# A conditioned attention layer and a GRU: waits exchanged at a step's first product, setup reordered, W_hh's load and the x1 tiles changed

### Which function is being tuned?

```python
# layer 0: attention with a conditioned RMS norm, residual over it
scale, shift = jnp.split(cond[:, None] @ W_emb + b_emb, 2, axis=-1)
xn = rms_norm(x, g_norm) * (1.0 + scale) + shift
q, k, v = heads(xn @ W_qkv)
q, k = rms_norm(q, g_q), rms_norm(k, g_k)
o = softmax(q @ k.T * 32 ** -0.5) @ v
x1 = x + o + o @ W_out
# layer 1: a GRU over the 256 rows of x1, residual over it
h = cond
for t in range(256):
    gi, gh = x1[:, t] @ W_ih + b_ih, h @ W_hh + b_hh
    r, z = sigmoid(gi_r + gh_r), sigmoid(gi_z + gh_z)
    n = tanh(gi_n + r * gh_n)
    h = (1 - z) * n + z * h
    out[:, t] = x1[:, t] + h
```

### Which lines change?

Five things change. (1) At a step's first product the wait for the transposed h comes ahead of the wait for the seed. (2) In the setup x is loaded and transposed first; W_emb is loaded and multiplied by chunks; Pool runs its rsqrts ahead of adding the identity to W_out, and VectorE takes one of the two first low parts of x; W_qkv's low parts are made by chunks, and a first projection runs its products with them last; the order of the first turns, of the transposes of batch 1 and of the copy of W_out's high part moves; the bank of one transpose is 4 instead of 6. (3) W_hh is loaded in eight transfers to all 128 partitions, before in eight to 32 partitions each. (4) The tiles of the residual and of x1 are two each, one for each half batch. (5) The second half of batch 14 is stored by blocks later, behind the transfers of the first x1.

```diff
-        xres = sb("xres", [128, D])
-        x1s = sb("x1s", [128, D])
+        xres0 = sb("xres", [128, D])
+        x1s0 = sb("x1s0", [128, D])
...
+        x1s = [x1s0, sb("x1s1", [128, D])]
+        xres = [xres0, sb("xres1", [128, D])]
...
             def load_residual(b, i):
-                if i:
-                    emptied(sp, ("out", b, 0))
-                elif b:
-                    emptied(sp, ("out", b - 1, 1))
-                sp.dma_start(xres, x[b, 128 * i:128 * i + 128, :]).then_inc(s_xr, 16)
+                if b:
+                    emptied(sp, ("out", b - 1, i))
+                sp.dma_start(xres[i], x[b, 128 * i:128 * i + 128, :]).then_inc(s_xr[i], 16)
...
+            load_x(0)
             sp.dma_start(cnat, cond).then_inc(s_lcd, 16)
-            sp.dma_start(wemb, W_emb.rearrange("(c p) n -> p c n", p=128)).then_inc(s_lwe, 16)
-            load_x(0)
+            for c in range(KC):
+                sp.dma_start(wemb[:, c, :], W_emb[128 * c:128 * c + 128, :]).then_inc(s_lwe[c], 16)
...
-                    for j in range(4):
-                        w = W_hh[128 * j:128 * j + 128, :].rearrange("(c f) n -> f c n", c=KC)
-                        sp.dma_start(whh[32 * j:32 * j + 32, :, 0:D], w[:, :, 2 * D:3 * D]).then_inc(s_lwh, 16)
-                        sp.dma_start(whh[32 * j:32 * j + 32, :, D:3 * D], w[:, :, 0:2 * D]).then_inc(s_lwh, 16)
+
+                    for c in range(KC):
+                        w = W_hh.rearrange("(j c f) n -> c j f n", j=4, c=KC)[c]
+                        sp.dma_start(whh[:, c, 0:D], w[:, :, 2 * D:3 * D]).then_inc(s_lwh, 16)
+                        sp.dma_start(whh[:, c, D:3 * D], w[:, :, 0:2 * D]).then_inc(s_lwh, 16)
                 if b:
                     store_x1(b - 1, 1)
-                load_residual(b, 0)
-                if b:
+                    load_residual(b, 1)
+                if b and b < NB - 1:
                     store_blocks(b - 1, 1)
             store_x1(NB - 1, 0)
-            load_residual(NB - 1, 1)
             load_x1(0)
             store_blocks(NB - 1, 0)
             sp.wait_ge(s_bz, 9)
             for j in range(4):
                 load_gx(0, j)
-            for tt in range(1, 3):
-                for a in range(4):
-                    load_blocks(tt, a)
+            for a in range(4):
+                load_blocks(1, a)
+
+            store_blocks(NB - 2, 1)
+            for a in range(4):
+                load_blocks(2, a)
...
                 if b:
-                    pe.wait_ge(s_xlo, 2 * b + 2)
-                for c in range(KC):
-                    if b == 0 and c < 3:
-
-                        pe.wait_ge(s_xlo, 1 if c < 2 else 2)
-                        pe.wait_ge(s_wsd, (3, 1 if c == 0 else 2, 4)[g])
...
+                    pe.wait_ge(s_xlo, 2 * b + 1)
+                if b:
+                    terms = [(c, xp, wp) for c in range(KC) for xp, wp in ((xh, wqh), (xl, wqh), (xh, wql))]
+                else:
+
+                    terms = [(c, xp, wqh) for c in range(KC) for xp in (xh, xl)] + [(c, xh, wql) for c in range(KC)]
+                for k, (c, xp, wp) in enumerate(terms):
+                    if k == 9 and between:
+                        between()
+                    if b == 0 and xp is xl and c in (0, 2):
+                        pe.wait_ge((s_xlo, s_xl0)[c // 2], 1)
+                    if b == 0 and k == 0:
+                        pe.wait_ge(s_xh, 1)
+                        pe.wait_ge(s_ws, (2, 1, 3)[g])
+                    elif b == 0 and k == 4:
+                        pe.wait_ge(s_xh, 2)
+                    elif b == 0 and wp is wql:
+                        pe.wait_ge(s_wsd, (KC, 0, 2 * KC)[g] + c + 1)
+                    last = pe.matmul(pB, xp[e2][:, c, m], wp[:, c, n], start=(k == 0), stop=(k == 3 * KC - 1))
...
                     if (q, c) == (0, 0):
+
+                        pe.wait_ge(s_hc, 2 * t if t else 1)
                         if t:
                             pe.wait_ge(s_sd, 2 * t - 1)
                         else:
                             pe.wait_ge(s_lwh, 128)
-                        pe.wait_ge(s_hc, 2 * t if t else 1)
...
             def out_sum(b, i):
                 v.wait_ge(s_op, 2 * b + i + 1)
-                v.wait_ge(s_xr, 16 * (2 * b + i + 1))
-                if i:
-                    v.wait_ge(s_xo[0], 16 * (b + 1))
-                    v.wait_ge(s_xb[0], 64 * (b + 1))
-                elif b:
-                    v.wait_ge(s_xo[1], 16 * b)
-                    v.wait_ge(s_xb[1], 64 * b)
-                v.tensor_tensor(x1s, ps[:, BANK["out", b, i], :], xres, ALU.add).then_inc(s_ev[BANK["out", b, i]], 1)
+                v.wait_ge(s_xr[i], 16 * (b + 1))
+                if b:
+                    v.wait_ge(s_xo[i], 16 * b)
+                    v.wait_ge(s_xb[i], 64 * b)
+                v.tensor_tensor(x1s[i], ps[:, BANK["out", b, i], :], xres[i], ALU.add).then_inc(s_ev[BANK["out", b, i]], 1)
...
             rsqrt_x(0)
             x_low(0, 0)
-            x_low(0, 1)
+            rsqrt_x(1)
+            rsqrt(0, 0, 1)
+            rsqrt(0, 1, 1)
+            rsqrt(0, 0, 0)
             g_.wait_ge(s_lwo, 16)
             for c in range(KC):
                 w = wout[:, c, 128 * c:128 * c + 128]
                 g_.tensor_tensor(w, w, ident, ALU.add).then_inc(s_wi, 1)
-            rsqrt_x(1)
-            rsqrt(0, 0, 1)
-            rsqrt(0, 1, 1)
-            rsqrt(0, 0, 0)
```

More of the change, by code:

```diff
@@ L52 @@
     PASS += [("recips", _p)] + [_x for _slot in slots(_p) for _x in _slot if _x]
-BANK = {p: 6 if p[0] in ("project", "out") or p == ("rows", 1, 1) else 7 for p in PASS}
+BANK = {p: 6 if p[0] in ("project", "out") else 4 if p == ("rows", 1, 1) else 7 for p in PASS}
 EMPTIED = {}
@@ L201, in sem @@
             return ctx.enter_context(nc.semaphore(name))
-        s_x, s_xr, s_lcd, s_lc, s_lwe, s_lwo, s_bl = (
-            sem(n) for n in ("x", "xres", "cond", "consts", "wemb", "wout", "biases"))
+        s_x, s_lcd, s_lc, s_lwo, s_bl = (sem(n) for n in ("x", "cond", "consts", "wout", "biases"))
+        s_xr = [sem("xres0"), sem("xres1")]
+        s_lwe = [sem(f"wemb{c}") for c in range(KC)]
         s_lw = {g: sem(f"wqkv{g}") for g in range(3)}
@@ L210, in cond_resid_kernel @@
                              "wq_low", "wo_high", "wo_low", "bias_sum"))
-        s_ssx, s_rx, s_xs, s_xT, s_xn, s_xh, s_xlo = (
-            sem(n) for n in ("x_squares", "x_rsqrt", "x_scaled", "x_turned", "x_affine", "x_high", "x_low"))
+        s_ssx, s_rx, s_xs, s_xT, s_xn, s_xh, s_xlo, s_xl0 = (
+            sem(n) for n in ("x_squares", "x_rsqrt", "x_scaled", "x_turned", "x_affine", "x_high", "x_low", "x_low_first"))
         s_qkv, s_sq, s_red, s_rq, s_nrm, s_qT, s_v = (
@@ L220, in cond_resid_kernel @@
                              "pv", "o", "o_high", "o_low", "out_proj"))
-        s_ev = {6: sem("bank6_empty"), 7: sem("bank7_empty")}
+        s_ev = {k: sem(f"bank{k}_empty") for k in (4, 6, 7)}
         s_qk0 = [sem("q_kept0"), sem("k_kept0")]
@@ L254, in load_residual @@
             def load_residual(b, i):
-                if i:
-                    emptied(sp, ("out", b, 0))
-                elif b:
-                    emptied(sp, ("out", b - 1, 1))
-                sp.dma_start(xres, x[b, 128 * i:128 * i + 128, :]).then_inc(s_xr, 16)
+                if b:
+                    emptied(sp, ("out", b - 1, i))
+                sp.dma_start(xres[i], x[b, 128 * i:128 * i + 128, :]).then_inc(s_xr[i], 16)
             def store_x1(b, i):
                 emptied(sp, ("out", b, i))
-                sp.dma_start(xscr[128 * i:128 * i + 128, b, :], x1s).then_inc(s_xo[i], 16)
+                sp.dma_start(xscr[128 * i:128 * i + 128, b, :], x1s[i]).then_inc(s_xo[i], 16)
             def store_blocks(b, i):
@@ L269, in store_blocks @@
                     sp.dma_start(xblk[128 * i:128 * i + 128, b, 128 * a:128 * a + 128].rearrange("t (c k) -> t c k", c=KC),
-                                 x1s.rearrange("p (c a k) -> p a c k", c=KC, a=4)[:, a]).then_inc(s_xb[i], 16)
+                                 x1s[i].rearrange("p (c a k) -> p a c k", c=KC, a=4)[:, a]).then_inc(s_xb[i], 16)
             def load_x1(tt):
@@ L326, in _ @@
                 if b == 1:
-                    sp.wait_ge(s_wsd, 4)
+                    sp.wait_ge(s_wsd, 3 * KC)
                     sp.wait_ge(s_ss, 1)
@@ L334, in _ @@
                     store_x1(b - 1, 0)
-                    load_residual(b - 1, 1)
+                    load_residual(b, 0)
                     store_blocks(b - 1, 0)
+                else:
+                    load_residual(0, 0)
+                    load_residual(0, 1)
                 if b == NB - 1:
@@ L440, in project @@
                 if b:
-                    pe.wait_ge(s_xlo, 2 * b + 2)
-                for c in range(KC):
-                    if b == 0 and c < 3:
-                        pe.wait_ge(s_xlo, 1 if c < 2 else 2)
```

(73 more changed lines are left out.)

### Where does the old version spend its time?

The page is one execution under the profiler, slowest core; times in us unless marked ns, Lnnn a source line. Parts: engine busy times, 40 slices in busy tenths (PEclk is TensorE's granted clock), DMA queues, the critical chain, the costliest instruction groups (busy, mean ns, idle before and its releaser), DMA issues.

```text
span 1764.4 us, 68344 instructions
## 1 busy us (share of the span) xinstructions
PE 1710.8 (97%) x28717; PEld 1398.3 (79%) x28717; DVE 1128.0 (64%) x4047; ACT 978.9 (55%) x3584; POOL 394.3 (22%) x481
## 2 busy tenths in 40 slices
PE   6899999999999998999999999999999999999986
PEld 4688888888888886588888888888888888888875
DVE  4677677667776676366666666666666666666654
ACT  3777777777777766044444444444444444444444
POOL 4533333333433433011111111111111111111111
PEclk9999999999999999899999999999999999999999
DMA  6032222211121215542333333323333233332320
GB/s 220 2 120 60 50 55 59 51 49 50 49 49 49 49 49 117 121 82 71 78 80 79 77 74 78 81 74 80 78 78 79 73 78 78 82 80 67 72 66 14
DMA packets 211498, 127.77 MB, mean 72 GB/s; under 512 B 79004, under 2 KB 193384, under 8 KB 211192
## 3 DMA queue, kind: packets, MB, share of 16 engines
q1 hardware_dynamic: 211192, 123.40, 28.5%
HBM read 73.01 MB, written 50.33 MB: 70 GB/s over the span
## 4 chain that ended last, share of the span: by engine, by line
PE 93%; DVE 1%; POOL 1%; issue 1%; DMA 1%; ACT 1%; SPq 0%; POOLq 0%; DVEq 0%
PE ps L663 38%; PE ps L635 19%; PE ps L450 14%; PE ps L496 7%; PE ps L532 5%; PE ps L477 4%; PE ps L511 3%; PE ps L458 2%; PE ps L432 1%; PE ps L519 1%; POOL rq L1168 1%; DMA wemb<-in_L_cond_W_emb_dram 0%; DMA xblk<-x1s 0%; DVE v L903 0%; DMA wout<-in_L_cond_W_out_dram 0%
## 5 line engine op out<-in xcount | busy, mean ns | idle before, releaser
L663 PE MATMUL ps<-whh,hT 128*32 128x192 f32 x16384 | 718.8, 327 | 17.4 <-DVE hT L929 17.4
L663 PEld LDWEIGHTS ps<-whh,hT 128*32 128x32 f32 x16384 | 603.5, 109 | 125.2 <-issue 75.9
L1115 ACT ACTIVATE v<-ps 128x128 f32<-128x128 f32 x512 | 139.6, 273 | 458.7 <-PE ps L663 458.7
L635 PE MATMUL ps<-wih,x1T 128*32 128x256 f32 x6144 | 385.4, 381 | 1.0 <-ACT x1T L1025 0.7
L1229 POOL TENSOR_TENSOR outG<-hG,GI 128x128 f32<-128x128 f32 x256 | 116.6, 456 | 943.9 <-DVE hG L922 943.9
L903 DVE SCALAR_TENSOR_TENSOR v<-v,ps 128x64 f32<-128x64 f32 x512 | 112.6, 220 | 293.9 <-ACT v L1115 293.9
L635 PEld LDWEIGHTS ps<-wih,x1T 128*32 128x32 f32 x6144 | 239.7, 110 | 70.5 <-issue 3.9
L1007 ACT ACTIVATE P<-ps,nmx 128x256 f32<-128x256 f32 x512 | 236.4, 482 | 1.9 <-DVE nmx L721 1.9
L1123 ACT ACTIVATE v<-v 128x64 f32<-128x64 f32 x512 | 131.5, 257 | 106.3 <-DVE v L908 106.3
L1168 POOL TENSOR_TENSOR rq<-msq,mh 128x16 f32<-128x16 f32 x64 | 185.6, 2899 | 5.5 <-POOL msq L1164 0.2
L721 DVE TENSOR_REDUCE nmx<-ps 128x4 f32<-128x1024 f32 x128 | 156.2, 1221 | 29.5 <-PE ps L477 29.5
(11 more groups left out here) (95 smaller groups left out, 1962.4 us busy)
## 6 DMA issues: line engine op xcount, KB each, us to landing
gscr<-nat SPq DMA_DIRECT2D x96, 256.0 KB, 2.7
GI<-gscr SPq DMA_DIRECT2D x128, 192.0 KB, 3.7
xb<-in_x_dram SPq DMA_DIRECT2D x16, 512.0 KB, 3.4
xres<-in_x_dram SPq DMA_DIRECT2D x32, 256.0 KB, 3.0
xscr<-x1s SPq DMA_DIRECT2D x32, 256.0 KB, 2.0
xblk<-x1s SPq DMA_DIRECT2D x128, 64.0 KB, 2.6
GI<-xscr SPq DMA_DIRECT2D x128, 64.0 KB, 2.7
out_dram<-outG SPq DMA_DIRECT2D x128, 64.0 KB, 2.9
```

The lines of the kernel that those rows point to most:

```text
L635: last = pe.matmul(F[G % 2][q, n], x1T[:, tt % 2, j, c, :], wih[:, c, g * D + 256 * half:g * D + 256 * half + 256], start=(c == 0), stop=( ...
L663: last = pe.matmul(ps[32 * j:32 * j + 32, q, 0:192], hT[:, 32 * c:32 * c + 32], whg[:, c, :, 128 * j + 64 * q:128 * j + 64 * q + 64], star ...
L1115: s.activation(v_rz[:, q, :], ps[:, q, 64:192], ACT.Tanh, scale=0.5).then_inc(s_tr, 1)
```

### What were the times without the change?

| | before |
|---|---|
| median of 3 runs | 1762.25 us |
| profiled execution, its own time | 1766.31 us |
| its span | 1764.4 us |
| mean granted TensorE clock | 0.993 |
| TensorE busy | 1710.8 us (97%) |
| VectorE busy | 1128.0 us (64%) |
| ScalarE busy | 978.9 us (55%) |
| Pool busy | 394.3 us (22%) |
| products of h with W_hh, 16384 records | 718.8 us |
| products of x1 with W_ih in that stage, 6144 records | 385.4 us |
| TensorE idle before the products of h | 17.4 us |

### What did the forecast say?

TensorE was taken to set the end almost everywhere, except in the recurrence, where a chain releases it. 1762.25 - 15 - 7 - 4 gave about 1736 us, set at 1739 for moved stalls, between 1728 and 1757 us.

### What happened to the run time?

The edit hardly moved the run time (-0.37%).

| | before | after |
|---|---|---|
| median | 1765.11 us (6 runs, 1761.26 to 1766.19) | 1757.72 us (6 runs, 1756.11 to 1759.35) |
| ratio, 95% interval | | 0.9963, 0.995 to 0.9976 |
| span of the profiled execution | 1764.4 us | 1757.2 us |
| first step of the recurrence begins | 742.99 us | 753.44 us |
| from there to the end of the span | 1021.4 us | 1003.8 us |

The change is 7.4 us faster, 0.4%. That is the rest of two large amounts: the recurrence is 17.6 us shorter, and it begins 10.5 us later.

The account below looks back on a forecast made before the run.

Parts of the forecast that it names:

- stalls that move: Whole kernel: what moved stalls give back puts the likeliest time at 1739 us, a little above the summed 1736 us.
- The waits at a step's first product: Recurrence: with the late wait first, about 0.06 us goes from each of 255 steps, 15 us.
- The passage to the recurrence: Before the recurrence: VectorE's 6.06 us wait for stored blocks goes, x1's chain starts earlier, the clock falls less; 7 us.
- The setup: Setup: rsqrts first on Pool, x transposed earlier, products with W's low parts last, against TensorE's 3.15 us stall; 4 us.
- The other side: Recurrence: dispatching the load behind the late wait costs another 0.06 us a step, giving 1773 us; chance of slower 0.08.

### Why was the prediction wrong?

The main cause of the small gain is W_hh's new load. It moves at 103 GB/s instead of about 200, x1's store and reload queue behind it, and TensorE stands 16.17 us ahead of the recurrence. With the load put back alone the kernel took 1738.72 us instead of 1757.72: 19 us, of which some 2 us can be scatter of the setup. In the profiles of the changed kernel and of one that differs from it only in that each transfer of W_hh is cut into four of 32 partitions, the recurrence begins at 753.44 and at 735.25 us, 18.2 us apart. With the new load alone in the kernel before, it took 1780.91 us against 1764.78, 16 us slower. The forecast was 1739 us between 1728 and 1757, the measured median is 1757.72. That the kernel with the old load came out at 1739 is in part luck: the exchanged waits and the second tiles gave 25.3 us where 22 were forecast, the setup about 1 where 4 were, the forecast had 3 us added for stalls that move, and the kernel before took 2.5 us more than the time it started from.

Point by point:

- **The waits at a step's first product, forecast at 15 us.** The prediction said that the late wait, placed second of two, costs about 0.06 us a step. That was right, and nearly so in size. With them exchanged alone the kernel was 16.9 us faster. The weight load follows the transposed h by 0.05 us instead of 0.11, the first product by 0.05 instead of 0.15, and a step lasts 3.89 us instead of 3.97. It was also right to count the steps that carry pieces of a later projection: from 761 us on they come 3.90 us apart, before 3.97. That the second wait is taken ahead of the load and the first with it is a reading that no run shows by itself.
- **The passage to the recurrence, forecast at 7 us for the second tiles and the later store of blocks.** The size was right for these two edits: put back as before, beside W_hh's old load, they cost 8.4 us (1747.07 against 1738.72). But the failed step is here, in "so the chain over the stored and reloaded x1 starts some 6 us earlier". The x1 tile was indeed written 3.5 us earlier in the profile, yet the first product on the reloaded x1 began 11.3 us later (725.18 against 713.90), since the queue that x1's store and reload run in was filled by W_hh for longer: the store took 13.54 us to land, with the old load about 2.0 us. The clock did not fall less either; it was granted at 0.50 from 715 to 725 us, while TensorE stood, and the first 192 products with W_ih took 12.20 us, before 13.00, with the old load 10.57. The prediction gave the new form of W_hh's load no term at all, neither in the sum nor among the ways to the other side. No row of the kernel before gives the new form's rate. But its trace showed that a term was needed: the old load ran at a DMA share of 1.03 and 197 GB/s just ahead of the store on which everything waited, so a change of its speed had to show there.
- **The setup, forecast at 4 us, for rsqrts that come first on Pool and an earlier x.** Too much. With the setup and the waits changed and all else as before the kernel took 1747.07 us, with the waits alone 1747.91: 0.8 us, which these runs can't tell from nothing. The stall that was read, 3.15 us until the first normalized k, did shrink, to 2.38 us in the changed kernel, and its first scores began 1.2 us earlier. But the next stall is Pool's as well: a rsqrt, W_out's low part (6.5 us) and two more rsqrts run without a break, and the clock fell to half just after it. With W_out's low part moved behind two of these rsqrts, the first store of x1 came 4.0 us earlier and the kernel took 1736.24 instead of 1738.72 us, with intervals that overlap. A wait that is shortened ahead of a longer one on the same engine pays only what the later one lets through.
- **The other side, a dispatch lost behind the late wait.** It did not happen: with the waits exchanged alone every step seen is shorter.

Along the chain of kernels that were run, the waits gave 16.9 us, the setup 0.8 and the second tiles with the later store 8.4, and W_hh's load took back 19.0, which leaves 7.1 us. As each is the difference of two neighbours in that chain, the sum has to come out and proves nothing. What the load costs depends on what is around it: 16.1 us in the kernel before, 19.0 behind the other changes.

On the load, the Trainium skill's page "DMA: Bandwidth & Descriptors", section "Why a DMA increments its semaphore by 16 and not by 1", says that the number of DMA engines of a transfer issued by the sync engine is the largest up to 16 that divides the slowest dimension of both sides. For the new form that dimension of the source is j, 4 entries; for the old form it is 32 on both sides. The traces agree: a DMA share of 0.26 is about 4 of 16, and the rate rose from 103 to 201 GB/s when pieces with a slowest dimension of 32 were used in the same order. Which engines carried it no run here shows.

### What carries over to other kernels?

Look at a transfer's slowest dimension after any rearrangement, and not only at the number of partitions it reaches: with a slowest dimension of 4 the load to all 128 partitions ran at half the rate of the one to 32, 103 against about 200 GB/s, and W_ih's load to 128 partitions with a slowest dimension of 128 ran at 361. Where a product waits for two semaphores on a chain that repeats, put the one that comes last first: it gave about 0.07 us a step, 17 us in 255 steps. And price every transfer that shares a queue with the store or load that ends a stage, also where the change seems to be about something else.

### What did the runs show of the hardware that was not expected?

- The order of two waits at one product, both needed and one long met, changed the lag from the last event to the weight load from 0.11 to 0.05 us and to the first product from 0.15 to 0.05 us, in the late steps seen, and the name of the releaser that the profile gives the load. The page "Perfetto Trace Analysis" of the Trainium skill, section "Identifying Dependency Chains", says that an instruction with waits on several engines may get separate semaphore instructions ahead of it for the additional ones. The lags fit that the second of two waits is such a separate one, which no run here shows by itself.
- A slow transfer also holds the engine that issues it: issuing W_hh's eight transfers took the sync engine from 686.18 to 703.56 us, single ones up to 4.76 us, while in the old form each took 0.42 to 0.51 us.
- The same bytes went at 201 GB/s with a DMA share of 0.65 in 32 transfers, which were issued without a break, and at 197 GB/s with a share of 1.03 in the old form's eight. A full share is no full rate: with W_ih's load, to 128 partitions and not 32, a share of 1.00 went with 361 GB/s. What the engines are busy with in the old form no run here shows.
